# Rows of 16384 bytes instead of 8192 for the adjacency in the second and third lap of the raw buffer

## The diff under test

In laps 1 and 2 a chunk becomes one row of up to 4096 words (16384 bytes) on each partition: four chunks of 4096 words and one of 3616 in each lap, where there were nine of 2048 and one of 1568. The bytes, their order in a lap and all units stay as they are. The places at which pieces of item_feat can be issued, between two chunks, become five in a lap where there were ten. Laps 0, 3 and 4 are cut as before.

```diff
 PIECE = 2048
+LONG_PIECE = 4096
@@ lay_out_chunks
         if lap == 0:
             cuts = cut(0, end, [1280, 1280, PIECE])
+        elif lap < TAIL_LAP - 1:
+            cuts = [(at, min(LONG_PIECE, end - at)) for at in range(0, end, LONG_PIECE)]
         elif lap < TAIL_LAP:
             cuts = cut(0, end, [PIECE])
```

## The program it belongs to

```
h   = item_feat @ W_item.T + b_item            # 10000 x 128
b   = x @ W_user.T + b_user                    # 10000 x 128
y   = x + relu(adj @ h + b)                    # adj: 10000 x 10000, float32
out = layernorm(y)                             # over the 128 features, eps 1e-5
```

## Baseline

| | us |
|---|---|
| time, median of 3 runs (185.83 to 187.18) | 185.91 |
| the profiled execution's own time | 186.36 |
| its span, slowest core (core 7) | 184.6 |
| spans of the eight cores | 182.0 to 184.6 |
| TensorE busy | 169.7 (92%) |
| VectorE busy | 141.0 (76%) |
| ScalarE busy | 110.9 (60%) |
| ScalarE waiting for a chunk to land, in 33 waits | 44.8 |
| median from issue to landing of a chunk of 1024 KB | 25.0 |
| DMA, mean over the span | 307 GB/s |

### Its profile

The page is one execution under the profiler, slowest core; times in us unless marked ns, Lnnn a source line. Parts: engine busy times, 40 slices in busy tenths (PEclk is TensorE's granted clock), DMA queues, the critical chain, the costliest instruction groups (busy, mean ns, idle before and its releaser), DMA issues.

```text
span 184.6 us, 2383 instructions; the slowest of 8 cores (182.0 to 184.6 us)
## 1 busy us (share of the span) xinstructions
PE 169.7 (92%) x900; PEld 142.9 (77%) x900; DVE 141.0 (76%) x145; ACT 110.9 (60%) x135; POOL 1.1 (1%) x8
## 2 busy tenths in 40 slices
PE   5089999999999999999989999997999999999981
PEld 1078888888788888888868888775888887787981
DVE  0047859798758879797868897695989968898961
ACT  3036356579574866476285856465855866597821
POOL 2000000000000000000000000000000000000000
PEclk9999999999999999999999999999999999999999
DMA  5899999999999999999999999999999999999111
GB/s 137 223 316 345 341 328 339 338 344 340 336 350 334 343 336 356 318 304 335 360 336 343 343 336 351 341 346 337 339 347 345 333 340 342 307 314 331 60 53 31
DMA packets 10866, 56.74 MB, mean 307 GB/s; under 512 B 1142, under 2 KB 2648, under 8 KB 5736
## 3 DMA queue, kind: packets, MB, share of 16 engines
q1 hardware_dynamic: 10568, 56.33, 90.9%
q10 hardware_dynamic: 288, 0.27, 0.9%
HBM read 55.96 MB, written 0.64 MB: 307 GB/s over the span
## 4 chain that ended last, share of the span: by engine, by line
PE 50%; DMA 34%; DVE 9%; ACT 3%; issue 1%; ACTq 0%
PE acc L420 42%; DMA raw<-adj_t 30%; DVE adj_lo L552 6%; PE ps_h L399 5%; DMA items<-item_t 4%; DVE h_sum L536 2%; ACT adj_hi L488 2%; PE ps_y L441 1%; PE acc L432 1%; ACT h_hi L477 1%; ACT squares L494 0%; DVE y L560 0%; DVE o L573 0%; ACTq L504 0%; ACT std L499 0%
## 5 line engine op out<-in xcount | busy, mean ns | idle before, releaser
L552 DVE TENSOR_TENSOR adj_lo<-raw,adj_hi 128x1250 fp32r<-128x1250 f32 (+4 forms) x87 | 113.2, 1335 | 13.3 <-ACT adj_hi L488 13.1
L488 ACT CAST adj_hi<-raw 128x1250 fp32r<-128x1250 f32 (+4 forms) x87 | 95.8, 1140 | 45.0 <-DMA raw<-adj_t 44.8
L420 PE MATMUL acc<-adj_hi,h_lo 128*128 128x496 f32 (+3 forms) x237 | 62.5, 367 | 3.0 <-ACT adj_hi L488 2.9
L420 PE MATMUL acc<-adj_lo,h_hi 128*128 128x496 f32 (+3 forms) x237 | 61.1, 361 | 0.2
L420 PE MATMUL acc<-adj_hi,h_hi 128*128 128x496 f32 (+3 forms) x237 | 60.3, 358 | 0.0
L420 PEld LDWEIGHTS acc<-adj_hi,h_lo 128*128 128x128 f32 (+1 forms) x237 | 40.2, 193 | 10.1 <-issue 4.4
L420 PEld LDWEIGHTS acc<-adj_lo,h_hi 128*128 128x128 f32 (+1 forms) x237 | 40.0, 192 | 9.0 <-DVE adj_lo L552 3.5
L420 PEld LDWEIGHTS acc<-adj_hi,h_hi 128*128 128x128 f32 (+1 forms) x237 | 40.6, 192 | 6.1
L536 DVE TENSOR_TENSOR h_sum<-ps_h,item_side 128x512 f32<-128x512 f32 (+2 forms) x21 | 13.8, 657 | 20.8 <-PE ps_h L399 20.8
L399 PE MATMUL ps_h<-item_side,items 128*128 128x128 f32 (+1 forms) x158 | 23.1, 297 | 5.9 <-DMA items<-item_t 5.9
L399 PEld LDWEIGHTS ps_h<-item_side,items 128*128 128x128 f32 (+1 forms) x158 | 21.1, 208 | 8.2 <-issue 7.6
(11 more groups left out here) (16 smaller groups left out, 8.5 us busy)
## 6 DMA issues: line engine op xcount, KB each, us to landing
raw<-adj_t SPq DMA_DIRECT2D x39, 1024.0 KB, 25.0
items<-item_t SPq DMA_DIRECT2D x8, 512.0 KB, 24.7
raw<-adj_t SPq DMA_DIRECT2D x2, 784.0 KB, 28.2
raw<-adj_t SPq DMA_DIRECT2D x3, 512.0 KB, 24.1
raw<-adj_t SPq DMA_DIRECT2D x2, 640.0 KB, 8.2
raw<-adj_t SPq DMA_DIRECT2D x1, 1183.0 KB, 28.6
raw<-adj_t SPq DMA_DIRECT2D x1, 927.0 KB, 24.2
raw<-adj_t SPq DMA_DIRECT2D x1, 912.0 KB, 23.6
```

The source lines that it names most:

```text
L420: last = nc.tensor.matmul(acc[s][:, 0:rows], weights[0:unit.parts, h_slot, unit.b0 + b, :], moving[0:unit.parts, at:at + rows], start=not ...
L488: nc.scalar.copy(split_of(adj_hi, u), raw_of(UNITS[u])).then_inc(hi_ready, 1)
L552: nc.vector.tensor_tensor(split_of(adj_lo, u), raw_of(UNITS[u]), split_of(adj_hi, u).bitcast(FP32), ALU.subtract).then_inc(lo_ready, 1)
```

## Timing with the edit

The kernel now needs 0.91% more time.

| | before | after |
|---|---|---|
| time, median, us | 186.16 (6 runs, 185.83 to 187.18) | 187.91 (6 runs, 187.43 to 188.86) |
| ratio after / before, 95% interval | | 1.0091 (1.0065 to 1.0118) |
| the profiled execution's span, slowest core, us | 184.6 | 186.4 |
| spans of the eight cores, us | 182.0 to 184.6 | 183.5 to 186.4 |
| TensorE waiting for pieces of item_feat, core 7, us | 5.9 in 1 wait | 9.5 in 3 waits |

What follows compares the result with a forecast made beforehand. DMA engines and TensorE were both taken as full, so landing times count. From 186.16 us before, 4.4 us late minus 1.6 us given back adds 2.8, giving 188.7 us, shaded to 188.0, range 185.8 to 189.6.

Steps and rivals of the forecast that it cites:

- Pieces fall behind the last long chunk, and TensorE stalls for them: Laps 1 and 2: item pieces go only between long chunks; stage 8's lands near 77.7 us, wanted at 74.87, stalling 2.9 us.
- TensorE comes 4.4 us late to stage 12: End of lap 2: stage 12's piece lands near 111.6 us, wanted at 107.24; 4.4 us late, earlier stall included.
- The lap behind the long ones gives back 1.6 us, its two waits: Lap 3, cut as before: TensorE's old waits of 0.61 and 0.98 us vanish as it comes late, returning 1.6 us.
- The sum: Whole kernel: 4.4 us late less 1.6 us given back leaves 2.8 us at the end, 188.7 us, shaded to 188.0.
- The row on which the step rested: Profile row read as TensorE busy without a gap after lap 3, so the remaining 2.8 us reaches the end.
- the shading of 0.7 us: Forecast end lowered from 188.7 to 188.0 us because landings may come somewhat earlier with longer rows.
- The likeliest case: Whole kernel slower by over 1%, chance 0.55; within 1% had 0.37.
- Half a chunk later, 3.1 us, is the lesser harm: Laps 1 and 2: a long chunk's first half lands only with its second, 3.1 us later; late pieces are worse.
- The other side, a DMA rate 5% higher: Laps 1 and 2: faster DMA, landings over 3 us earlier, no stalls, about 183.6 us; faster by over 1% had 0.08.

## Review

### Why the prediction was right in its mechanism and off in its sizes

**The main cause.** TensorE works through the body in stages of four units and, at the start of each, makes one group of h from a piece of item_feat. The long chunks leave fewer places at which a piece of item_feat can enter the load queue, so the pieces for stages 8 and 12 of the body fall behind the last long chunk of their laps, and TensorE, which makes h in program order, cannot go on before they land. On the slowest core the h products of stage 12 begin at 112.95 instead of 107.24 us. With the rows of 16384 bytes kept and these two pieces put back to their old places in the stream (those for stages 6 and 10 then stand 1 MB earlier than before), the kernel took 185.61 us beside 185.5 for the kernel before, a ratio of 1.0002 (0.9976 to 1.0029); with rows of 8192 bytes and only the pieces moved to where the long chunks put them, it took 188.09 us, a ratio of 1.0148 (1.0102 to 1.0193). The whole change measured 1.0091 (1.0065 to 1.0118). With the pieces early, the row length itself costs and brings nothing beyond that interval.

**"Pieces fall behind the last long chunk, and TensorE stalls for them": right.** TensorE of the slowest core waited 1.92 us for the piece of stage 8 and 1.99 us for that of stage 12, two waits that the kernel before did not have. Against the course before it stood 3.6 us back at stage 8, where a stall of 2.9 us was forecast; the wait is shorter than the delay because units of long chunks had held TensorE up on the way (0.60 us at 66.33 us).

**"TensorE comes 4.4 us late to stage 12": right in its working.** The step took the landing of the piece from the landing of the last chunk of that lap before, as the same byte of the stream. Over the eight cores that byte landed at 110.9 us in the mean before and at 111.1 us after. Worked out for each core, the step gives 4.4 to 5.6 us, 4.9 in the mean; measured were 4.0 to 6.2, 5.1 in the mean. On the slowest core it was 5.71 us, as the piece landed at 112.91 us and not near 111.6. A lateness of that size was there before any long row travelled: on this core ScalarE began 1.6 us later on a chunk of the first lap, which stands ahead of all long ones in the queue (first before, then after; start, duration, what, idle time before it).

```profile
41.17 2.38 ACT L488 CAST adj_hi<-raw 128x1250 fp32r<-128x1250 f32 x2 [1.22 <-DMA raw<-adj_t]
```

```profile
42.77 3.51 ACT L491 CAST adj_hi<-raw 128x1250 fp32r<-128x1250 f32 x3 [2.78 <-DMA raw<-adj_t]
```

So the 1.3 us are a difference between the two executions more than one between the kernels: from before to after, the landing of the byte at the end of the third lap moved by -0.9 to +1.3 us, depending on the core, and by 0.1 us in the mean.

**"The lap behind the long ones gives back 1.6 us, its two waits": too small by more than half.** From the start of stage 12 to the end the slowest core needed 77.36 us before and 73.45 us after: 3.91 us came back. The sum counted the two idle times that the timeline marks, 0.61 and 0.98 us. But a late unit holds TensorE up more than once, for its rounded part and again for its low part, and the distance from one stage's h products to the next shows the whole loss: the two stages took 8.89 and 9.27 us before and 7.76 and 7.75 us after, 2.65 us in all. The tail, which the sum took for free of waits, gave back another 1.2 us: its first accumulation began 3.04 us later than before (145.12 against 142.08 us), and its last ended 1.84 us later (181.17 against 179.33 us). The row on which the step rested, TensorE busy for 20.00 of the 20 us from 140 us on, does not show such waits: after the change it reads 20.00 as well, and yet the first 90 accumulations of the tail took 19.66 us before and 19.14 after.

```profile
142.08 19.66 PE acc L420 x90
```

```profile
145.12 19.14 PE acc L423 x90
```

The right size can be had without adding waits: after the change the time from stage 12 to the end is 73.43 to 73.49 us on every core, without waits for chunks or pieces, and whatever it was longer than that before is slack.

**The sum.** It gave 4.4 - 1.6 = 2.8 us, shaded to 2.1; on the slowest core it was 5.71 - 3.91 = 1.80 us, the 1.8 us by which its span grew. On the mean of the cores it was 5.1 - 3.1 = 2.0 us. The term that was wrong is the slack, 1.6 us where 3.9 came back on this core and 3.1 in the mean. That 188.0 us came near 187.91 is luck: the 2.3 us of slack that were missing on the slowest core were made up by a stream that landed 1.3 us late there and by the shading of 0.7 us, which had no ground, as it allowed for landings that come earlier with longer rows, and they did not. The likeliest case was put at slower by over 1%; the ratio is just under that.

**"Half a chunk later, 3.1 us, is the lesser harm": right, and now sized.** With the pieces in their old places, units did wait up to 1.49 us for long chunks on the slowest core, and stage 12 began at 107.95 to 110.31 us on the eight cores; the slack took it up, and the ratio was 1.0002. But it took up all of the slack on six cores (73.29 to 73.37 us from there to the end), so the long chunks came free only because their delay just fitted.

**The other side, a DMA rate 5% higher: it did not come.** The engines were at a busy share of 1.00 with rows of 8192 bytes already, and the rate went from 338 to 340 GB/s. A packet of 8192 bytes took 309 ns in the median; one of 16384 bytes took 618 ns between 52 and 76 us and 676 ns between 80 and 110 us (core 7), so it carries twice as much in twice the time or more. The Trainium skill, in DMA: Bandwidth & Descriptors, section Bandwidth, has the rate of a transfer grow from 341 GB/s at 1 MB to 425 GB/s at 16 MB, on one core with the other of its pair idle. Here all eight cores stream, with transfers queued some 25 us deep, and the step from 1 MB to 2 MB shows no such growth.

**What the prediction did not have: the clock behind a stall.** With long rows in the third lap alone (the second lap in rows of 8192 bytes, as before) the kernel took 188.90 us, a ratio of 1.0177 (1.0146 to 1.0208), more than with both laps long. In the profiled execution TensorE of three cores fell to half its clock just after the wait for stage 12 and needed 74.97 to 75.01 us for the rest, the other five 73.34 to 73.47 us; the two slowest cores are among the three. No core did so after the wait for stage 12 in the profiled execution of the whole change. But three cores of that execution (3, 4 and 5) did after their waits of 1.82 to 2.03 us for the piece of stage 8: that stage took them 9.40 to 9.41 us, the others 7.84 to 7.86, and they still came to stage 12 with at most 0.77 us to wait for its piece, so the loss was covered. The two kernels were not timed side by side, and whether the clock makes the difference between their medians is not shown beyond these two executions. So a stall at a point behind which no slack is left costs its own length and, on some cores, 1.5 us more. The Trainium skill, in TensorE: Matmul & The Clock Gate, section HAM oscillation, describes matmul work that starts at the low clock after a wait for DMA; the trace agrees (a granted clock of 0.50 after a wait of 2.07 us with short rows and moved pieces). The traces also show waits of 1.99, 2.13 and 2.92 us without it. What tells these apart is not shown.

**Where a delay may lie.** The long rows in the second lap alone took 186.73 us, a ratio of 1.0055 (1.0033 to 1.0078). Its stall is at stage 8, and I had expected the later slack to take it up whole. On the slowest core TensorE was late enough (79.41 us) to run from there to stage 12 without a gap, and it needed 74.28 us from there to the end, 0.8 us more than the work alone; so the stall and the landings behind it share that core's end, and their parts are not separated. The two laps together cost less than the third alone, whose stage 12 began at 110.29 to 112.03 us, as late as with both laps long (110.03 to 112.95 us): the delays of the laps do not add, as the later landing sets the course.

### What to carry to other kernels

When transfers are made longer on a queue that carries several streams, look at what else enters that queue between them: a small transfer that a program needs in order can land late by the length of a long one, and here that made the cost. To price a delay, measure how long the bound engine needs from that point to the end when it never waits; what the trace shows above that is the slack, and only the delay beyond it costs. Take the landings from several cores, as one core's stream can be a microsecond early or late in one execution. If longer chunks are wanted, order the small pieces by the time at which they are needed, not by the chunk boundaries that happen to be there.

### What the runs showed of the hardware

- Rows of 16384 bytes move no faster than rows of 8192 when the engines are full: 338 to 340 and 336 to 339 GB/s over the eight cores, at a busy share of 1.00.
- After a wait of some 2 to 3 us TensorE's granted clock fell to 0.50 on some cores and not on others of the same execution: with the third lap alone long, a wait of 1.95 us with the fall and of 2.13 without; with short rows and moved pieces, of 2.96 us with it and of 2.92 without. A fall cost about 1.5 us.
- Busy time of TensorE in the profile can hide short waits: the window from 140 to 160 us reads 20.00 us busy before and after, while the same 90 accumulations took 19.66 and 19.14 us.
